# Three stages of an eight-stage network merged into blocks of their own: quantised FFN, single-head attention, expert choice

## The diff under test

The quantised FFN issues its loads, norms, quantises and up-projects in one block: rows are turned by groups of four tiles as they are normed, the row maximum is taken before turning, the splits go by groups, the output weights' scales are found behind the splits, and GpSimd adds the output bias to X ahead of the second maximum. The hidden maxima are taken four slices at a time, and the first group of the down-projection is rounded tile by tile.

```diff
+                pe_rows(pe, 0)
+                pe_weights(pe)
+                for g in range(1, NG):
+                    pe_rows(pe, g)
+                pe_weights_back(pe)
+                pe.wait_ge(w_int_ready, NC)
+                for g in range(NG):
+                    pe.wait_ge(x_ready, g + 1)
+                    for f in range(NF):
+                        pe_up(pe, g, f)
...
+                pool.wait_ge(b_loaded, 32)
+                pool.tensor_tensor(k.X[:], k.X[:], b_out[:].unsqueeze(1).broadcast_to([P, NT, D]),
+                                   ALU.add).then_inc(bias_added, 1)
+                pool.wait_ge(max_step, 2 * NG + 1)
+                pool.partition_all_reduce(sc[:, 6:7], sc[:, 5:6], P, bass.bass_isa.ReduceOp.max).then_inc(max_step, 1)
...
+                split(0)
+                split(1)
+                low(0)
+                split(2)
+                low(1)
+                split(3)
+                v.wait_ge(w_out_loaded, 16)
+                link(v.tensor_reduce(w_amax[:, 0, :], w_out[:], AX.X, ALU.max, apply_absolute_value=True))
...
+                low(2)
+                low(3)
+                for h in range(2 * NG):
+                    g, f0 = h // 2, h % 2 * HALF
+                    v.wait_ge(gelu_done, HALF * (h + 1))
+                    v.tensor_reduce(absmax[:, h:h + 1], hidden[:, f0:f0 + HALF, g * GN:(g + 1) * GN],
+                                    AX.XY, ALU.max, apply_absolute_value=True).then_inc(max_step, 1)
...
+                round_tile(0, 0)
+                for q in range(GT):
+                    if q + 1 < GT:
+                        round_tile(q + 1, 0)
+                    round_tile(q, 1)
...
```

```diff
+            sp.dma_start(mask[:, 0:GT, :], mask_v[:, 0:GT, :]).then_inc(mask_loaded[0], 16)
+            sp.dma_start(CT[:], ctx_v).then_inc(ctx_loaded, 16)
+            for n, dst in (("gamma", gamma), ("beta", beta)):
+                sp.dma_start(dst[:], rows_v[n]).then_inc(rows_loaded, 16)
+            for g in range(1, NG):
+                sp.dma_start(mask[:, g * GT:(g + 1) * GT, :], mask_v[:, g * GT:(g + 1) * GT, :]).then_inc(mask_loaded[g], 16)
...
+            def group_root(g):
+                tiles = slice(g * GT, (g + 1) * GT)
+                pool.wait_ge(out_var, g + 1)
+                pool.tensor_tensor(out_work[:, 2, tiles], out_work[:, 1, tiles], out_work[:, 4, tiles],
+                                   ALU.pow).then_inc(out_root, 1)
...
+            turn_rows(0)
+            score(0)
+            score(1)
+            for g in range(1, NG):
+                turn_rows(g)
+            pe.wait_ge(ctx_loaded, 16)
+            for t in range(NT):
+                turn(t)
+                if t + 2 < NT:
+                    score(t + 2)
+                mix(t)
...
+            def apply(t):
+                v.scalar_tensor_tensor(out=O[:, t, :], in0=O[:, t, :], scalar=out_work[:, 0, t:t + 1], in1=gamma[:],
+                                       op0=ALU.subtract, op1=ALU.mult).then_inc(applied, 1)
+            def add_row(t):
+                v.wait_ge(applied, 2 * t + 1)
+                v.wait_ge(beta_added, t + 1)
+                v.scalar_tensor_tensor(out=k.X[:, t, :], in0=O[:, t, :], scalar=out_work[:, 2, t:t + 1], in1=k.X[:, t, :],
+                                       op0=ALU.mult, op1=ALU.add).then_inc(applied, 1)
+            row_statistics(v, None if k.stats_made else k.X, k.stats, ln_work, stats_done, step, var_ready, root_ready)
+            normalise_rows(0, 2 * GT)
+            find_max(0)
+            find_max(1)
+            normalise_rows(2 * GT, NT)
+            v.wait_ge(rows_loaded, 32)
+            def finish(t):
+                apply(t)
+                add_row(t)
+                v.wait_ge(applied, 2 * t + 2)
+                v.bn_stats(out=k.stats[:, t, :], in_=k.X[:, t, :])
+            for t in range(NT):
+                invert_sum(t)
+                if t + 2 < NT:
+                    find_max(t + 2)
+                if t >= 1:
+                    row_statistic(t - 1)
+                if t >= GT:
+                    g = t // GT - 1
+                    if t % GT == 0:
+                        group_variance(g)
+                    else:
+                        if t % GT == 1:
+                            group_scale(g)
+                        finish(g * GT + t % GT - 1)
+                        if t % GT == 3:
+                            finish(g * GT + 3)
+            row_statistic(NT - 1)
+            group_variance(NG - 1)
+            group_scale(NG - 1)
+            for t in range(NT - GT, NT):
+                finish(t)
+            k.stats_made = True
...
```

```diff
+        def dve_hot(v, e):
+            if e >= 2:
+                v.wait_ge(listed, e - 1)
+            for sb in range(SB):
+                v.scalar_tensor_tensor(out=paid[:, e % 2, :, sb, :],
+                                       in0=block_of[:, :, e].unsqueeze(2).broadcast_to([P, NT, PARTS]),
+                                       scalar=float(sb), in1=payload[:, :, e, :],
+                                       op0=ALU.is_equal, op1=ALU.mult).then_inc(hot_ready, 1)
+            v.tensor_tensor(hot[:, e % 2, :, :], slots[:].unsqueeze(1).broadcast_to([P, NT, P]),
+                            pos_lo[:, :, e].unsqueeze(2).broadcast_to([P, NT, P]), ALU.is_equal).then_inc(hot_ready, 1)
+        def pe_list(pe, pI, e):
+            pe.wait_ge(hot_ready, (SB + 1) * (e + 1))
+            if e >= 1:
+                pe.wait_ge(list_kept, 2 * e)
+            out = pI[:, 0:SB * PARTS]
+            for t in range(NT):
+                ins = pe.matmul(out, hot[:, e % 2, t, :], paid[:, e % 2, t, :, :].rearrange("p s j -> p (s j)"),
+                                start=t == 0, stop=t == NT - 1)
+            ins.then_inc(listed, 1)
...
+                    turn(g)
+                    route(g - 1)
+                route(NG - 1)
...
+                pe.wait_ge(ranks_ready, 3)
+                for j in range(2):
+                    pe.matmul(pp[:, j * P:(j + 1) * P], k.before[:], flag[:, j, :], start=True, stop=False)
+                    ins = pe.matmul(pp[:, j * P:(j + 1) * P], k.ones[:], ahead[:, j, :], start=False, stop=True)
+                ins.then_inc(ranked, 1)
+                pe_list(pe, pI, 0)
...
+                for n in range(STEPS):
+                    link(v.tensor_scalar(mid[:], cuts[:, n, :], low(n), None, ALU.add))
+                    link(v.tensor_tensor(over[:], keyT[:].unsqueeze(1).broadcast_to([P, CUTS, P]),
+                                         mid[:].unsqueeze(2).broadcast_to([P, CUTS, P]), ALU.is_gt))
+                    with nc.allow_low_precision("counts up to 128 are exact in bf16"):
+                        v.tensor_reduce(part[:], over[:], AX.X, ALU.add).then_inc(compared, 1)
+                    meanwhile(n)
+                    v.wait_ge(counted, n + 1)
+                    link(v.tensor_scalar(held[:, n % 2, 0:CUTS], pc[:, 0:CUTS], float(TOP), step_width(n),
+                                         ALU.is_ge, ALU.mult))
+                    link(v.tensor_reduce(low(n + 1), held[:, n % 2, :], AX.X, ALU.add))
...
+                list_at_up = {0: 2, 2: 3, 4: 4, 6: 5}
+                list_at_down = {0: 6, 2: 7}
+                pe_list(pe, pI, 1)
+                pe_turn(pe, 0)
+                for e in range(E):
+                    pe.wait_ge(x_kept, NC * (e + 1))
+                    pe.wait_ge(w_in[e % 2], (e // 2 + 1) * 32)
+                    for f in range(NF):
+                        if e == 0 and f in list_at_up:
+                            pe_list(pe, pI, list_at_up[f])
+                        pe_up(pe, e, f)
+                    if e + 1 < E:
+                        pe_turn(pe, e + 1)
+                    pe.wait_ge(gelu_done, (e + 1) * NF)
+                    for sb in range(SB):
+                        if e == 0 and sb in list_at_down:
+                            pe_list(pe, pI, list_at_down[sb])
+                        pe_down(pe, e, sb)
...
```

More of the change, by code:

```diff
@@ L1841, in _, with pe_up @@
                     for f in range(NF):
[L1842 to L1844 removed]
+                        ins = pe.transpose(ptb[:, c, f * P:(f + 1) * P], w_turn_b[:, f, c * P:(c + 1) * P], k.identb[:])
+                    ins.then_inc(w_back, 1)
+            def pe_up(pe, g, f):
+                n = g * NF + f
+                if n >= 4:
+                    pe.wait_ge(gelu_done, n - 3)
+                else:
+                    pe.wait_ge(w_copied, 4)
+                i = 0
+                for part in (x_hi, x_lo):
+                    for c in range(NC):
+                        ins = pe.matmul(ps[:, n % 4, :], w_int[:, c, f * P:(f + 1) * P],
+                                        part[:, c, g * GN:(g + 1) * GN], start=i == 0, stop=i == 3)
+                        i += 1
+                ins.then_inc(summed, 1)
@@ new lines, in _, with act_rows @@
+            @block.tensor
+            def _(pe):
+                pe_rows(pe, 0)
```

(150 more changed lines are left out.)

735 lines of the change are left out of this document (378 added, 357 removed).

## The computation

```python
x = x + _L0_ffn_ref(_layernorm(x), W_in, b_in, W_out, b_out)
...
x = x + _L3_xattn_ref(_layernorm(x), ctx_1024, ctx_1024, mask, gamma, beta)
x = x + _L3_ffn_ref(_layernorm(x), Wg, W1, b1, W2, b2)

def _L0_ffn_ref(x, W_in, b_in, W_out, b_out):       # FF = 1024
    W_in_sim = quantize_w8_per(W_in, axis=0)         # round(w * 127 / absmax) / scale
    W_out_sim = quantize_w8_per(W_out, axis=1)
    x_sim = quantize_a16(x)                          # one absmax of the whole tensor, 32767 levels
    hidden = gelu(x_sim @ W_in_sim + b_in)
    return quantize_a16(hidden) @ W_out_sim + b_out

def _L3_xattn_ref(q, k, v, mask, gamma, beta):       # one head, 512 keys per batch
    logits = einsum('bsd,btd->bst', q, k) / sqrt(256)
    logits = where(mask == 0, NEG, logits)
    x = softmax(logits) @ v
    return layernorm(x, eps=1e-5) * gamma + beta

def _L3_ffn_ref(x, Wg, W1, b1, W2, b2):              # E = 8 experts, FF = 1024, k = 512
    S = sigmoid(xt @ Wg).T
    G, I = top_k(S, k)                               # each expert chooses 512 of 2048 rows
    ex = xt[I]
    hid = gelu(einsum('ekh,ehf->ekf', ex, W1) + b1)
    out = (einsum('ekf,efh->ekh', hid, W2) + b2) * G
    return zeros.at[I].add(out)
```

## Baseline

| | us |
|---|---|
| time, median of 3 runs (2089.01 to 2097.72) | 2091.37 |
| time of the profiled execution | 2095.39 |
| its span | 2093.7 |

### Profiler output for the unedited kernel

One profiled execution on the slowest core, in us unless ns is written; L12 is line 12 of the kernel. 1 busy time (PEld: TensorE's weight loads), 2 busy tenths in 40 slices (PEclk: granted clock), 3 DMA queues, 4 the chain that ended last, 5 costly groups with the idle time before them and its releaser, 6 DMA issues. The chain is left out here.

```text
span 2093.7 us, 23999 instructions
## 1 busy us (share of the span) xinstructions
PE 1625.4 (78%) x8031; PEld 999.3 (48%) x8036; DVE 1085.9 (52%) x1968; ACT 686.1 (33%) x1177; POOL 408.2 (19%) x438
## 2 busy tenths in 40 slices
PE   4999279678886369999678899947996943079997
PEld 3998148642223336665434222444654533046665
DVE  5988674579993431111658788633213574811011
ACT  1111250327773542222243566533222220012221
POOL 3542300221000034210613000000000810023332
PEclk9999689878898579999878999989999975579999
DMA  3000100000001611111333220020001206014441
GB/s 103 1 2 1 43 0 7 17 1 1 1 1 51 227 44 45 45 45 33 107 110 116 82 62 17 1 56 0 0 0 35 86 5 181 0 31 113 117 121 20
DMA packets 97067, 101.12 MB, mean 48 GB/s; under 512 B 36976, under 2 KB 80816, under 8 KB 96720
## 3 DMA queue, kind: packets, MB, share of 16 engines
q1 hardware_dynamic: 85280, 78.84, 12.4%
q0 software_dynamic: 11696, 21.09, 4.4%
HBM read 77.58 MB, written 22.02 MB: 48 GB/s over the span
## 5 line engine op out<-in xcount | busy, mean ns | idle before, releaser
L933 DVE TENSOR_REDUCE m_m<-m_ring 128x1 f32<-128x512 f32 x256 | 158.6, 683 | 12.6 <-PE m_ring L794 10.6
L906 ACT ACTIVATE m_PT<-m_pst 128x1024 f32<-128x1024 f32 x128 | 127.9, 1023 | 95.8 <-PE m_pst L843 95.8
L1180 ACT ACTIVATE r_PT<-r_pst 128x512 f32<-128x512 f32 x256 | 136.1, 605 | 66.4 <-PE r_pst L1128 66.3
L1204 DVE TENSOR_REDUCE r_mx<-r_ring 128x2 f32<-128x1024 f32 x128 | 151.7, 1219 | 11.2 <-PE r_ring L1082 8.7
L3287 DVE TENSOR_TENSOR ee_y<-ee_py,e_b 128x256 f32<-128x256 f32 x32 | 13.6, 425 | 218.3 <-PE ee_py L3229 218.3
L2426 DVE TENSOR_TENSOR ce_av<-ce_gl,ce_pu 128x512 f32<-128x512 f32 x40 | 27.5, 688 | 183.1 <-ACT ce_gl L2394 183.1
L3219 PE MATMUL ee_ps<-ee_xgT,e_W 128*128 128x512 f32 x256 | 113.7, 603 | 0.9 <-ACT ee_xgT L3257 0.9
L3229 PE MATMUL ee_py<-e_W,ee_hid 128*128 128x256 f32 x512 | 112.6, 381 | 1.2 <-ACT ee_hid L3265 0.8
L2796 POOL COPY s_qT<-XNT 128x256 f32 x16 | 6.3, 397 | 509.3 <-DMA s_beta<-in_L_xattn_beta_dram 509.3
L794 PE MATMUL m_ring<-m_KA,m_QA 97*128 97x512 bf16 x256 | 87.3, 398 | 22.8 <-PEq L1369 11.9
L3229 PEld LDWEIGHTS ee_py<-e_W,ee_hid 128*128 128x128 f32 x512 | 96.6, 190 | 16.4 <-issue 1.8
(11 more groups left out here) (682 smaller groups left out, 3344.2 us busy)
## 6 DMA issues: line engine op xcount, KB each, us to landing
e_W<-in_L_ffn_W_dram SPq DMA_DIRECT2D x16, 1024.0 KB
c_results_by_slot<-ce_ys SPq DMA_DIRECT2D x40, 128.0 KB, 1.7
c_Wg<-in_L_ffn_Wg_dram SPq DMA_DIRECT2D x1, 4096.0 KB
c_Wu<-in_L_ffn_Wu_dram SPq DMA_DIRECT2D x1, 4096.0 KB
c_Wd<-in_L_ffn_Wd_dram SPq DMA_DIRECT2D x1, 4096.0 KB
s_mask<-in_mask_BxSxS_ik_dram SPq DMA_DIRECT2D x16, 256.0 KB, 2.6
m_q_rows<-m_pieces SPq DMA_DIRECT2D x24, 128.0 KB
m_k_rows<-m_pieces POOLq DMA_DIRECT2D x24, 128.0 KB, 3.5
```

The lines of the kernel that those rows point to most:

```text
L906: act.activation(PT[:, p, j, :, :].rearrange("p a s -> p (a s)"), pst[:, n % 2, :], ACT.Exp, scale=0.25).then_inc(exp_done, 1)
L933: v.tensor_reduce(m[:, Q % 2, n % 4, n // 4:n // 4 + 1], bank(at), AX.X, ALU.max).then_inc(ring_free, 1)
L1180: act.activation(PT[:, kc, j, :], pst[:, n % 3, :], ACT.Exp, scale=0.25).then_inc(exp_done, 1)
L1204: v.tensor_reduce(mx[:, Q % 2, qt, 2 * pair:2 * pair + 2], ring[:, at % 2, :, :], AX.X, ALU.max).then_inc(place_free, 1)
```

## A guess before measuring

No single engine was taken to bound the changed stretches, which are chains of several engines with idle gaps. Savings of 28 (quantised FFN), 20 (single head) and 49 us (expert choice) sum to 97, giving 1994 us, range 1976 to 2020.

## Measured

The kernel now needs 4.6% less time.

The changed kernel takes 1995.78 us (median of 4 runs, 1992.13 to 2004.54), the kernel before in the same rounds 2094.14 us (4 runs): a ratio of 0.9538, 95% interval 0.9497 to 0.958, or 98.4 us less. The profiled execution, the fastest of the four, took 1992.13 us; its span is 1990.4 us.

A forecast was written before the change was run, and what follows sets the result against it.

The forecast's parts named there:

- second maximum over the partitions: Quantised FFN: GpSimd's rounding (21 us) and bias addition (about 8 us) hold it until near 273 instead of 298.5 us, 25 us off.
- Rounding by tiles: Quantised FFN: rounding tile by tile was to take 3 more us off after the second maximum.
- The loop: Single head: the loop proper starts only about 11.5 us earlier, after the remaining rows are turned.
- The norm inside the loop: Single head: with the output norm VectorE needs some 4.3 us per tile against PE's 3.88, costing 5 us over 12 tiles.
- The tail: Single head: the tail of about 18 us shrinks to about 10.
- fifteen search steps: Expert choice: a search step goes from 3.28 to about 2.1 us, fifteen times, 17 us off.
- Ranks by matmul: Expert choice: ranks by matmul instead of running sums take some 5 us instead of 20, 15 us off.
- the deferred tables and lists: Expert choice: seven of eight hot tables (17.71 us for eight) move under the experts' fetch and matmuls, 15 us off.
- Routing: Expert choice: routing by groups under the norm, 6 us off.
- Lists between the experts' matmuls: Experts, where PE is busy 231.21 of 243 us: six lists between their matmuls cost 4 us.
- The fear: Experts: hot tables and gathers hold each other up, 15 us for each of eight, giving 2114 us; chance of slower 0.01.
- the stages would add up: Whole kernel: little overlaps, since the stages stand one after another, so the savings 28 + 20 + 49 sum to 97 us.

## Afterwards

### Why the prediction was right

The forecast was 1994 us, built as three sums of 28, 20 and 49 us off 2091.37; the kernel takes 1995.78 us against 2094.14 before, 98.4 us less. The main terms held; several others were off and cancelled, and that part of the closeness is luck. The main cause is that three stages lost waits and chained small operations. Between the two profiles the quantised FFN went from 151.7 to 124.9 us, the single-head attention from 114.6 to 93.9, and expert choice from 131.4 to 79.2 up to its first expert and from 243.6 to 245.8 behind it: 26.9 + 20.7 + 52.2 - 2.2 = 97.6 us. Undoing one function at a time in the changed kernel cost 33.3 us for the FFN (25.6 in its own stretch), 24.4 us for the single head (20.5), and 45.9 us for expert choice, in sum 5 us more than the whole gain, which is within the spread of the runs; expert choice alone in the old kernel gave 47.0 us. The largest single part is expert choice, about half.

Point by point:

- FFN, forecast 28 us, 26.9 in the profile. The norm no longer waits behind the block of loads: 5.7 us forecast, 5.65 measured. The up-projection was to start 29.4 us earlier against the start of the stage; it started 29.1 us earlier (25.8 instead of 54.9 us). The second maximum over the partitions was to be held by GpSimd, through 21 us of rounding and 8 us of bias addition, until about 273 us, 25 us off. GpSimd did hold it, and it came 25.2 us earlier against the start of the stage (61.8 instead of 87.0 us), but by other terms, which cancelled by luck: GpSimd rounded the weights in 14.8 us (245.36 to 260.18) and added the bias in 8.85 us, and then started the maximum only 5.78 us later, at 274.78, a gap that no term of the sum had. That the gap belongs to GpSimd and not to VectorE, whose input came at 272.03, is seen in the five profiles with the new FFN: it is 5.70 to 5.79 us from the end of the bias addition in each, and 2.75 to 3.47 us from the input. An estimate from these numbers: with the bias addition somewhere else, GpSimd would be ready at 260.18 + 5.78 = 265.96 us, and the maximum could start with its input, some 2.6 us sooner. No run tried it, and what GpSimd does in the gap is open. Rounding by tiles was to give 3 us; the down-projection starts 3.63 us after the maximum instead of 6.30. Its matmuls then took 1.0 us more.
- Single head, forecast 20 us, 20.7 in the profile. Two of its terms were off and cancelled, by luck. The loop was to start 11.5 us sooner and started 7.1 us sooner: the first two tiles' scores took 6.46 us from 1579.38 us on, at a granted clock of 0.50 until 1584.99 us, where they had taken 5.35 in the kernel before and two tiles in the loop take 3.76 at 1.00; and VectorE normed the last eight tiles only behind the two tiles' maxima, from 1587.21 to 1590.06 us. How the missing 4.4 us divide between these was not tried. The norm inside the loop was to cost 5 us, because VectorE would need 4.3 us a tile against PE's 3.88. It cost nothing: eight tiles with all the norm's work took VectorE 31.44 us, 3.93 each (long and short ones alternate), while PE started a tile's transposition every 3.88 to 3.91 us up to the last tile (the code finds each maximum two tiles ahead, which is the likely reason that PE did not feel the long ones), and from the first transposition to the last mixing it is 60.75 us against 60.78. The tail, from the last mixing to the last work on X, was to shrink from 18 to 10 us and went from 18.7 to 11.0; the 5.33 us of separate statistics behind it went as forecast.
- Expert choice, forecast 49 us, 50.0 in the profile and 46 to 47 by the times. The fifteen search steps gave 15.5 us (17 forecast; 33.35 instead of 48.87 us). Ranks by matmul gave 14.5 (15), the deferred tables and lists 16.2 (15). Routing was to give 6: in the changed kernel's profile it and what stands around it gave 10.1 us, but with the router at the lower clock, as in five of six profiles, about 4 to 5. Lists between the experts' matmuls were to cost 4 us and cost 2.2 to 2.7.
- The step that was missed in this sum is the fetch of expert 0's rows, from the last list ahead of the experts to the first up-projection matmul. It was taken as unchanged and grew from 11.1 to 15.2 us. The fear that VectorE's hot tables (one comparison of 128x2048 numbers for each expert) and GpSimd's gathers hold each other up was stated as the way to a slower kernel, at 15 us for each of eight experts and with no row to show it. The hold is real: with VectorE kept still until expert 0's rows had come (one run, whose time of 1991.93 us is not told apart from the changed kernel's), the first gather issues took 1.25 and 1.00 us instead of 3.22 and 2.27, and the fetch 9.7 us. But a hold ends 0.87 us after its table of 2.28 us, and the last table is done at 1761.83 us, 17.2 us after the first up-projection matmul, so it lengthened one fetch, by 5.0 of the 5.5 us between the two kernels' fetches; most of the rest is a list's matmuls that moved. Deferring them still gained: with all eight lists made first the kernel took 2012.15 us.
- The Trainium skill, "SBUF — State Buffer", section "Who interferes with whom", says that a VectorE instruction with two SBUF inputs contends with a GpSimd instruction that reads SBUF, and that the port pair they share is an exclusive lock. The traces agree: the tables have two SBUF inputs, the gathers take their row numbers from SBUF, and an issue that started beside a table ended 0.87 us after it. The same section infers that such a VectorE operation leaves the making of DMA descriptors alone. These gathers were held, and there the measurement decides; whether by the reading of the row numbers or by something else in the issue, no run here tells.
- That the stages would add up held, within about 5 us. The two profiled spans differ by 103.3 us; the 5.7 us above 97.6 are unchanged code, 7.2 us less in the stages between and 1.5 us more in the first. It is not the change: with the new FFN ahead of them the unchanged stages took 1233.7, 1241.3, 1241.2, 1233.1 and 1234.5 us. What makes them differ is open.

### What to carry to other kernels

A stage that is made of blocks is priced by the moments at which its engines come free, not by its work: here PE had the same 98 and 70 us to do and the stages lost 27 and 21 us. When work is moved beside a transfer that GpSimd issues, look at what VectorE will be running in those microseconds: here each gather issue that started beside a 2.28 us comparison of two SBUF inputs waited for its end. When work is put on GpSimd ahead of an operation that others wait for, count the gap behind it too, 5.8 us here. Check a granted clock before a term is carried over from one stretch to another: the same scores took 6.46 us mostly at 0.50, and 3.76 at 1.00. And cut the profile of a long kernel at the borders of its unchanged stages first: they alone moved by 8 us from run to run, more than some terms of the sum.

### What the runs showed that was not expected

- A GpSimd gather issue of 1.00 us takes 2.2 to 3.2 us if it starts beside a VectorE comparison of 128x2048 f16 with both inputs in SBUF, and ends about 0.9 us after it (1.12 for the first); one that began 0.41 us before the comparison took 1.06 us.
- PE busy without a gap for 16.83 us, on f32 products of 128x8 columns and transpositions, stayed at a granted clock of 0.50 in one profile (routing was at 0.50 in five of six), and the same code had a mean of 0.79 in another and took 10.94 us.
- GpSimd started its maximum over the partitions 5.70 to 5.79 us after its bias addition had ended, in five profiles, though the input was there 2.75 to 3.47 us before the start. In the kernel before, where GpSimd had stood for 34.22 us ahead of it, the same operation started 0.14 us after its input. The cause was not tried.
